# A recurrent token mixer: the receptance product on float32r halves in place of fp16 halves

**Profiler page.** The page is one execution under the profiler, slowest core; times in us unless marked ns, Lnnn a source line. Parts: engine busy times, 40 slices in busy tenths (PEclk is TensorE's granted clock), DMA queues, the critical chain, the costliest instruction groups (busy, mean ns, idle before and its releaser), DMA issues. The chain is left out here.

```text
span 998.7 us, 15710 instructions
## 1 busy us (share of the span) xinstructions
PE 903.7 (90%) x4620; PEld 446.2 (45%) x4684; DVE 938.4 (94%) x1264; ACT 720.9 (72%) x1171; POOL 847.4 (85%) x782
## 2 busy tenths in 40 slices
PE   2678999999999999999999999999999999999997
PEld 2344444444444444444444444444444444444543
DVE  5799999999999999999999999999999999999972
ACT  3377777777777777777777777777787777777862
POOL 1247989989889898988989988899898989989986
PEclk8779999999999999999999999999999999999999
DMA  9001222222222222212222122221222222221111
GB/s 325 12 1 53 75 64 77 72 74 74 67 78 65 74 74 66 81 63 74 74 69 76 65 74 74 74 74 63 74 74 74 74 63 74 73 74 43 43 43 53
DMA packets 40580, 71.57 MB, mean 72 GB/s; under 512 B 5744, under 2 KB 5744, under 8 KB 40560
## 3 DMA queue, kind: packets, MB, share of 16 engines
q1 hardware_dynamic: 40560, 71.33, 21.6%
HBM read 37.75 MB, written 33.55 MB: 71 GB/s over the span
## 5 line engine op out<-in xcount | busy, mean ns | idle before, releaser
L713 POOL TENSOR_TENSOR gate<-gate 128x512 f32<-128x512 f32 x128 | 202.6, 1583 | 74.0 <-ACT gate L458 74.0
L304 PE MATMUL R_ps<-wr_hi,r_hi 128*128 128x512 f16 x512 | 195.3, 381 | 53.2 <-ACT gate L417 53.2
L724 POOL TENSOR_TENSOR gate<-gate 128x512 f32<-128x512 f32 x127 | 213.6, 1682 | 0.6
L717 POOL TENSOR_TENSOR r_lo<-r,r_hi 128x512 f16<-128x512 f32 x128 | 188.7, 1474 | 23.8 <-ACT r_hi L394 16.2
L304 PE MATMUL VO_ps<-wvo_hi,v_hi 128*128 128x512 f16 x512 | 194.1, 379 | 0.0
L305 PE MATMUL R_ps<-wr_lo,r_hi 128*128 128x512 f16 x512 | 194.0, 379 | 0.0
L306 PE MATMUL R_ps<-wr_hi,r_lo 128*128 128x512 f16 x512 | 194.0, 379 | 0.0
L305 PE MATMUL VO_ps<-wvo_lo,v_hi 128*128 128x512 f16 x512 | 194.0, 379 | 0.0
L306 PE MATMUL VO_ps<-wvo_hi,v_lo 128*128 128x512 f16 x512 | 194.0, 379 | 0.0
L582 DVE SCALAR_TENSOR_TENSOR v<-state,bmix,tv 128x512 f32<-128x512 f32 x128 | 181.8, 1420 | 0.0
L726 POOL TENSOR_TENSOR x_sb<-x_sb,gate 128x512 f32<-128x512 f32 x127 | 161.4, 1271 | 10.0
(11 more groups left out here) (120 smaller groups left out, 1375.3 us busy)
## 6 DMA issues: line engine op xcount, KB each, us to landing
x_sb<-in_L_attn_x_dram SPq DMA_DIRECT2D x128, 256.0 KB, 2.6
out_dram<-x_sb SPq DMA_DIRECT2D x128, 256.0 KB, 2.0
gate<-in_L_attn_Wr_dram SPq DMA_DIRECT2D x1, 1024.0 KB, 6.3
gate<-in_L_attn_Wo_dram SPq DMA_DIRECT2D x1, 1024.0 KB, 8.4
wv_in<-in_L_attn_Wv_dram SPq DMA_DIRECT2D x1, 1024.0 KB, 10.9
rhs_in<-in_L_ffn_rhs_dram SPq DMA_DIRECT2D x1, 1024.0 KB, 12.6
mix<-n_L_attn_time_mix_v_dram SPq DMA_DIRECT2D x1, 2.0 KB, 3.5
mix<-n_L_attn_time_mix_r_dram SPq DMA_DIRECT2D x1, 2.0 KB, 3.3
```

The source lines that it names most:

```text
L304: pe.matmul(bank[:, :], hi[:, g, c, cols], w_hi[:, c, :], start=(c == 0), stop=False)
L713: pool.tensor_tensor(sf[:, r % 2, :], sf[:, r % 2, :], f1[:, r % 2, :], ALU.mult).then_inc(silu_done, 1)
L717: pool.tensor_tensor(r_lo[:, g, c, :], r32[:, p, :], r_hi[:, g, c, :], ALU.subtract).then_inc(r_lo_done, 1)
L724: pool.tensor_tensor(sf[:, r % 2, :], sf[:, r % 2, :], p2[:, r % 2, :], ALU.mult).then_inc(prod_done, 1)
```

**Starting point.**

- Time, median of 3 runs: 999.16 us (997.09 to 1000.72)
- Span of the profiled execution: 998.7 us
- TensorE matmul busy: 903.7 us (90%)
- TensorE weight load busy: 446.2 us (45%)
- VectorE busy: 938.4 us (94%)
- ScalarE busy: 720.9 us (72%)
- GpSimd busy: 847.4 us (85%)
- HBM traffic: 71 GB/s over the span
- Mean granted TensorE clock: 0.984 of full

**Task.**

```python
def layernorm(x, eps=1e-5):
    m, v = mean(x, -1), var(x, -1)
    return (x - m) / sqrt(v + eps)

xn = layernorm(x)                                   # x: (8, 2048, 512) float32
d = exp(-exp(time_decay))                           # per channel
state[t + 1] = xn[t] + state[t] * d; prev[t] = state[t]
v_in = xn * mix_v + prev * (1 - mix_v)
r_in = xn * mix_r + prev * (1 - mix_r)
s = sigmoid(r_in @ Wr.T) * ((v_in @ Wv.T) @ Wo.T)
# int8 product: rows of xn and columns of rhs scaled by absmax / 127, rounded
g = silu(int8_matmul(xn, rhs) * lhs_scale * rhs_scale)
out = x + s * g
```

**Patch.** The upper and lower halves of r and of Wr become float32r (four bytes) in place of fp16. Wr is no longer scaled by a power of two of its maximum, so the reduction of its maximum, the maximum over partitions and the steps behind it go away, and the sigmoid reads the bank without a scale. To make room, the ring of the integer rows qT is halved and the transposed Wo takes the place of the loaded Wr. The scaling of the product of Wv and Wo stays.

```diff
--- before.py
+++ after.py
...
@@ -84,9 +85,9 @@
         r32 = sb("r32", [P, 2, GTOK])
         v_hi = sb("v_hi", [P, 2, HC, GTOK], F16)
         v_lo = sb("v_lo", [P, 2, HC, GTOK], F16)
-        r_hi = sb("r_hi", [P, 2, HC, GTOK], F16)
-        r_lo = sb("r_lo", [P, 2, HC, GTOK], F16)
-        qT = sb("qT", [P, 2 * GT, HC * P], BF16)
+        r_hi = sb("r_hi", [P, 2, HC, GTOK], F32R)
+        r_lo = sb("r_lo", [P, 2, HC, GTOK], F32R)
+        qT = sb("qT", [P, GT, HC * P], BF16)
         gate = sb("gate", [P, 8, H])
         f1 = gate[:, 0:2, :]
         sf = gate[:, 2:4, :]
@@ -94,8 +95,8 @@
         p2 = gate[:, 6:8, :]
         wvo_hi = sb("wvo_hi", [P, HC, H], F16)
         wvo_lo = sb("wvo_lo", [P, HC, H], F16)
-        wr_hi = sb("wr_hi", [P, HC, H], F16)
-        wr_lo = sb("wr_lo", [P, HC, H], F16)
+        wr_hi = sb("wr_hi", [P, HC, H], F32R)
+        wr_lo = sb("wr_lo", [P, HC, H], F32R)
         wq = sb("wq", [P, HC, H], BF16)
         rscale = sb("rscale", [P, H])
         ident = sb("ident", [P, P])
@@ -119,19 +120,19 @@
         amix = sb("amix", [P, 2, HC])
         bmix = sb("bmix", [P, 2, HC])
 
-        wmax = sb("wmax", [P, 5])
-        wall = sb("wall", [P, 5])
-        wbound = sb("wbound", [P, 2])
-        wpow = sb("wpow", [P, 2])
-        wrec = sb("wrec", [P, 2])
-        wscale = sb("wscale", [P, 2])
-        wback = sb("wback", [P, 2])
-        wrow = sb("wrow", [P, 2, HC])
+        wmax = sb("wmax", [P, 3])
+        wall = sb("wall", [P, 3])
+        wbound = sb("wbound", [P, 1])
+        wpow = sb("wpow", [P, 1])
+        wrec = sb("wrec", [P, 1])
+        wscale = sb("wscale", [P, 1])
+        wback = sb("wback", [P, 1])
+        wrow = sb("wrow", [P, HC])
 
         wo_in, wr_in = gate[:, 0:HC, :], gate[:, HC:2 * HC, :]
         wv_in = sb("wv_in", [P, HC, H])
         rhs_in = sb("rhs_in", [P, HC, H])
-        woT = sb("woT", [P, HC, H])
+        woT = wr_in
         colmax = sb("colmax", [P, H])
         rinv = sb("rinv", [P, H])
         colscale = sb("colscale", [P, HC])
...
@@ -312,7 +313,7 @@
                 wait(pe, q_done, u + 2)
                 wait(pe, f1_done, u + 1)
                 for c in range(HC):
-                    last = pe.matmul(F_ps[:, :], qT[:, (r + 1) % (2 * GT), c * P:(c + 1) * P], wq[:, c, :],
+                    last = pe.matmul(F_ps[:, :], qT[:, (r + 1) % GT, c * P:(c + 1) * P], wq[:, c, :],
                                      start=(c == 0), stop=(c == HC - 1))
                 last.then_inc(F_done, 1)
 
@@ -365,10 +366,10 @@
                     act.wait_ge(consts_ready, 1)
                     act.activation(early_sigmoid[:, :], zero[:, :], ACT.Sigmoid)
                 if u == -5:
-                    act.wait_ge(wr_scale_ready, 1)
+                    act.wait_ge(mix_ready, 1)
                     for c in range(HC):
                         act.wait_ge(wr_turned, c + 1)
-                        act.activation(wr_hi[:, c, :], wr_banks[c][:, :], ACT.Copy, scale=wrow[:, 1, c:c + 1]).then_inc(wr_hi_ready, 1)
+                        act.activation(wr_hi[:, c, :], wr_banks[c][:, :], ACT.Copy, scale=cinv[:, 1, c:c + 1]).then_inc(wr_hi_ready, 1)
 
             def halve_wvo(u):
                 if u == -2:
...
@@ -397,7 +398,7 @@
 
             def integers(u, r):
                 wait(act, yT_done, u + 4)
-                act.activation(qT[:, (r + 3) % (2 * GT), :], YT_ps.bitcast(I16), ACT.Identity,
+                act.activation(qT[:, (r + 3) % GT, :], YT_ps.bitcast(I16), ACT.Identity,
                                bias=neg_base[:, 0:1]).then_inc(q_done, 1)
 
             def normalise(u, r):
@@ -414,7 +415,7 @@
 
             def receptance(u, r):
                 wait(act, R_done, u + 2)
-                act.activation(sr[:, (r + 1) % 2, :], R_ps[:, :], ACT.Sigmoid, scale=wback[:, 1:2]).then_inc(sr_done, 1)
+                act.activation(sr[:, (r + 1) % 2, :], R_ps[:, :], ACT.Sigmoid).then_inc(sr_done, 1)
 
             def slot(u, r):
                 if filling(u):
@@ -486,15 +487,14 @@
 
                 return dve.tensor_reduce(wmax[:, at:at + 1], w.rearrange("p c n -> p (c n)"), AX_X, ALU.max, apply_absolute_value=True)
 
-            def weight_scale(m, done):
-
-                one = slice(m, m + 1)
-                then(dve.tensor_scalar(wpow[:, one], wbound[:, one], 1e-30, None, ALU.max))
-                then(dve.tensor_scalar(wpow[:, one].bitcast(I32), wpow[:, one].bitcast(I32), EXPONENT, None, ALU.bitwise_and))
-                then(dve.reciprocal(wrec[:, one], wpow[:, one]))
-                dve.tensor_scalar(wback[:, one], wpow[:, one], 2.0 ** -14, None, ALU.mult)
-                then(dve.tensor_scalar(wscale[:, one], wrec[:, one], 2.0 ** 14, None, ALU.mult))
-                dve.tensor_scalar(wrow[:, m, :], cinv[:, m, :], wscale[:, one], None, ALU.mult).then_inc(done, 1)
+            def weight_scale(done):
+
+                then(dve.tensor_scalar(wpow[:, :], wbound[:, :], 1e-30, None, ALU.max))
+                then(dve.tensor_scalar(wpow[:, :].bitcast(I32), wpow[:, :].bitcast(I32), EXPONENT, None, ALU.bitwise_and))
+                then(dve.reciprocal(wrec[:, :], wpow[:, :]))
+                dve.tensor_scalar(wback[:, :], wpow[:, :], 2.0 ** -14, None, ALU.mult)
+                then(dve.tensor_scalar(wscale[:, :], wrec[:, :], 2.0 ** 14, None, ALU.mult))
+                dve.tensor_scalar(wrow[:, :], cinv[:, 0, :], wscale[:, :], None, ALU.mult).then_inc(done, 1)
 
             def lower_half(lo, bank, hi, scale, c, hi_ready, ready):
                 dve.wait_ge(hi_ready, c + 1)
@@ -515,22 +515,16 @@
                     dve.tensor_tensor(amix[:, :, :], mix[:, :, :], cpow[:, :, :], ALU.mult)
                     dve.tensor_tensor(bmix[:, :, :], omix[:, :, :], cpow[:, :, :], ALU.mult).then_inc(mix_ready, 1)
 
-                    dve.tensor_reduce(wmax[:, 1:2], cinv[:, 1, :], AX_X, ALU.max)
-                    dve.tensor_reduce(wmax[:, 2:3], cinv[:, 0, :], AX_X, ALU.max)
-                    dve.wait_ge(wr_loaded, 16)
-                    largest(wr_in, 0).then_inc(wr_max, 1)
+                    dve.tensor_reduce(wmax[:, 0:1], cinv[:, 0, :], AX_X, ALU.max)
                 if u == -8:
-                    dve.wait_ge(wr_max_all, 1)
-                    then(dve.tensor_tensor(wbound[:, 1:2], wall[:, 0:1], wall[:, 1:2], ALU.mult))
-                    weight_scale(1, wr_scale_ready)
                     dve.wait_ge(wo_loaded, 16)
-                    largest(wo_in, 3)
+                    largest(wo_in, 1)
                 for at, c in ((-5, 0), (-5, 1), (-4, 2), (-4, 3)):
                     if u == at:
-                        lower_half(wr_lo[:, c, :], wr_banks[c], wr_hi[:, c, :], wrow[:, 1, c:c + 1], c, wr_hi_ready, wr_ready)
+                        lower_half(wr_lo[:, c, :], wr_banks[c], wr_hi[:, c, :].bitcast(F32), cinv[:, 1, c:c + 1], c, wr_hi_ready, wr_ready)
                 if u == -5:
                     dve.wait_ge(wv_loaded, 16)
-                    largest(wv_in[:, :, :], 4).then_inc(wvo_max, 1)
+                    largest(wv_in[:, :, :], 2).then_inc(wvo_max, 1)
                 if u == -4:
                     dve.wait_ge(rhs_loaded, 16)
 
@@ -539,10 +533,10 @@
                 if u == -3:
 
                     dve.wait_ge(wvo_max_all, 1)
-                    then(dve.scalar_tensor_tensor(out=wbound[:, 0:1], in0=wall[:, 3:4], scalar=float(H), in1=wall[:, 4:5],
+                    then(dve.scalar_tensor_tensor(out=wbound[:, :], in0=wall[:, 1:2], scalar=float(H), in1=wall[:, 2:3],
                                                   op0=ALU.mult, op1=ALU.mult))
-                    then(dve.tensor_tensor(wbound[:, 0:1], wbound[:, 0:1], wall[:, 2:3], ALU.mult))
-                    weight_scale(0, wvo_scale_ready)
+                    then(dve.tensor_tensor(wbound[:, :], wbound[:, :], wall[:, 0:1], ALU.mult))
+                    weight_scale(wvo_scale_ready)
 
                     dve.wait_ge(colmax_turned, 1)
                     then(dve.tensor_reduce(colscale[:, :], R_ps[:, :].rearrange("p (c k) -> p c k", k=P), AX_X, ALU.max))
...
@@ -690,10 +684,8 @@
                 pool.memset(state[:, c, 0:1], 0.0).then_inc(carry_done, 1)
 
             def prepare(u):
-                if u == -9:
-                    over_partitions(wall[:, 0:3], wmax[:, 0:3], wr_max, wr_max_all)
                 if u == -5:
-                    over_partitions(wall[:, 3:5], wmax[:, 3:5], wvo_max, wvo_max_all)
+                    over_partitions(wall[:, :], wmax[:, :], wvo_max, wvo_max_all)
                 if u == -2:
                     pool.wait_ge(rinv_ready, 1)
                     for c in (0, 1):
@@ -714,7 +706,7 @@
                 if live(u, 5):
                     c, g, p = (r + 5) % GT, ((r + 5) // GT) % 2, (r + 5) % 2
                     wait(pool, r_hi_done, u + 6)
-                    pool.tensor_tensor(r_lo[:, g, c, :], r32[:, p, :], r_hi[:, g, c, :], ALU.subtract).then_inc(r_lo_done, 1)
```

(12 more changed lines are left out.)

**Estimate beforehand.** The prediction took VectorE as the fullest engine in the steady state, with TensorE close behind. From 999.2 us, minus 5 us in the fill and plus 1 us in the steady state gave 995 us, range 984 to 1,015.

**After the run.** The kernel now needs 0.86% more time.

The changed kernel takes 1,007.5 us (median of 3 runs, 1,006.97 to 1,007.97) against 999.16 us: a ratio of 1.0086, 95% interval 1.0066 to 1.0106. It is slower by 8.3 us. The profiled execution has a span of 1,005.2 us.

A forecast was written before the change was run, and what follows sets the result against it.

The forecast's parts named there:

- 0.12 us more fits in the 29.9 us that GpSimd waits in 55 tiles: Loop, GpSimd's subtraction writing four bytes: 1600 ns against 1479 ns, the extra absorbed by waits of 0.54 us per tile.
- VectorE is the fullest engine, at 196.25 us busy of 200.: Steady state: VectorE is busiest, TensorE close behind with 186.35 us; a trifle may come back through VectorE.
- float32r as one pass at the rate of the halves: nothing is added: TensorE's 12 receptance matmuls per tile: still 0.215 us apart, 0.19 us weight loads hidden; the largest assumption.
- The strongest way to slower: Receptance matmuls: float32r streams at 0.43 us, 2.6 us more per tile less 0.46 us gap, plus 273 us; one in eight.
- The fill gains 5 us: Fill: the 6.36 us wait for Wr's maximum and 2.29 us reduction vanish; about half of some 9 us kept.

**Why the prediction was wrong.**

**The outcome.** 995 us was forecast, 4 us faster than before, and 1,007.5 us measured, 8.3 us slower than the 999.16 us before. The main cause is that GpSimd's subtraction r_lo = r32 - r_hi, the lower half of r, now reads r_hi with four bytes, takes about 0.12 us longer, and stands in the ring of instructions that sets the time of a tile. With the float32r tiles of r written but no float32r matmul the kernel took 1,005.3 us, against 993.31 us with fp16 tiles and the rest of the change kept. With no float32r matmul and r_hi too back in fp16 it took 992.94 us, and with r_hi in four bytes but the subtraction cut to 464 of 512 columns 994.58 us.

**The step that failed: "0.12 us more fits in the 29.9 us that GpSimd waits in 55 tiles".** The loop was to lose 0 to 1 us and lost about 12, because the slack was not there. The size of 0.12 us was met, but by luck: the prediction laid it to the four-byte store of the result, and with r_lo alone stored in four bytes the subtraction is as long as in fp16 (1,462 against 1,461 ns). The read of r_hi is what lengthens it. This is the ring in the kernel after, for one tile (start, duration, engine):

```profile
512.13 1.28 POOL L718 TENSOR_TENSOR x_sb<-x_sb,gate 128x512 f32<-128x512 f32 x1
...
513.50 0.63 ACT L459 ACTIVATE gate<-gate 128x512 f32<-128x512 f32 x1 [0.83 <-POOL x_sb L718]
514.09 0.75 DVE L574 SCALAR_TENSOR_TENSOR r<-state,bmix,tr 128x512 f32<-128x512 f32 x1
514.21 1.77 POOL L705 TENSOR_TENSOR gate<-gate 128x512 f32<-128x512 f32 x1 [0.65 <-ACT gate L459]
514.76 1.77 DVE L576 SCALAR_TENSOR_TENSOR v<-state,bmix,tv 128x512 f32<-128x512 f32 x1
...
515.94 1.72 POOL L709 TENSOR_TENSOR r_lo<-r,r_hi 128x512 fp32r<-128x512 f32 x1
...
517.21 0.99 DVE L582 TENSOR_TENSOR v_lo<-v,v_hi 128x512 f16<-128x512 f32 x1
...
517.62 1.74 POOL L716 TENSOR_TENSOR gate<-gate 128x512 f32<-128x512 f32 x1
...
519.44 1.30 POOL L718 TENSOR_TENSOR x_sb<-x_sb,gate 128x512 f32<-128x512 f32 x1
```

GpSimd ends a tile's output (L718). ScalarE's sigmoid of the next tile (L459) waits for that, by its wait on out_done, and GpSimd's first product (L705) waits for the sigmoid. So the idle time "<-ACT gate L459" before L705 is no spare time: it is the way from GpSimd to ScalarE and back, and a longer r_lo hardly shrinks it: between 300 and 700 us it is 28.1 us in 55 tiles with fp16 tiles and 25.8 us in 54 in the kernel after, 0.51 and 0.48 us each. From one L718 to the next are 7.31 us here. A tile of the same kind in the kernel with fp16 tiles:

```profile
506.62 1.27 POOL L718 TENSOR_TENSOR x_sb<-x_sb,gate 128x512 f32<-128x512 f32 x1
...
507.99 0.63 ACT L459 ACTIVATE gate<-gate 128x512 f32<-128x512 f32 x1 [0.69 <-POOL x_sb L718]
...
508.70 1.79 POOL L705 TENSOR_TENSOR gate<-gate 128x512 f32<-128x512 f32 x1 [0.65 <-ACT gate L459]
509.27 1.76 DVE L576 SCALAR_TENSOR_TENSOR v<-state,bmix,tv 128x512 f32<-128x512 f32 x1
...
510.45 1.60 POOL L709 TENSOR_TENSOR r_lo<-r,r_hi 128x512 f16<-128x512 f32 x1
...
511.72 0.88 DVE L582 TENSOR_TENSOR v_lo<-v,v_hi 128x512 f16<-128x512 f32 x1
512.02 1.72 POOL L716 TENSOR_TENSOR gate<-gate 128x512 f32<-128x512 f32 x1
...
513.82 1.27 POOL L718 TENSOR_TENSOR x_sb<-x_sb,gate 128x512 f32<-128x512 f32 x1
```

Here it is 7.20 us. The difference is 0.11 us, and r_lo alone is 1.72 - 1.60 = 0.12 us longer. Not every tile is of this kind: in one of four, GpSimd runs its small row statistics while ScalarE takes the sigmoid, and in one of four r_lo waits 0.34 us for r_hi. But between 300 and 700 us all four kinds are 0.11 to 0.12 us longer in the kernel after. Over some 120 tiles that makes 13 to 14 us; the runs gave 12.0 us.

**"VectorE is the fullest engine, at 196.25 us busy of 200."** So it is recorded, but part of it is waiting inside an instruction. In the kernel with fp16 tiles VectorE's v_lo, the lower half of v, ends at 512.60 us, 0.55 us after r_lo (512.05 us). In the kernel after the ends are 518.20 and 517.66 us, 0.54 us apart. The code gives v_lo no wait on r_lo, yet between 300 and 700 us it ends 0.53 to 0.56 us behind it in every tile of both kernels, whether it starts 0.2, 0.6 or 1.27 us after it. In most tiles v stands in the same way behind L705; it takes 1.77 us there, where r (L574), the same operation just ahead of it, takes 0.75 us. GpSimd waits likewise: in the tile after, L705, L709 and L716 take 1.77, 1.72 and 1.74 us, and each of them takes 1.26 to 1.30 us where VectorE has no two-input instruction beside it. The Trainium skill, "SBUF — State Buffer", section "Who interferes with whom", says that a VectorE instruction with two SBUF inputs contends with a GpSimd instruction that reads SBUF, because its second input comes through the read interface that the two engines share, and it calls the shared pair of ports an exclusive lock. By that rule v_lo's 1,175 ns is the longer subtraction seen from the other side and no second cost, and the constant 0.53 to 0.56 us in these traces agrees.

**"float32r as one pass at the rate of the halves: nothing is added" was nearly right in its effect.** The pass is 7% longer, 0.231 us against 0.2155 us, and the first matmul of a product stands 0.33 us ahead of the second (0.23 us in fp16), so that the 12 matmuls take 0.27 us more per tile. In the loop TensorE's gap ahead of the receptance product took it. With float32r matmuls but fp16 tiles of r that gap is 14.4 us in 400 us, against 25.8 us with fp16 matmuls, while the tiles come at the same pace. That kernel took 995.5 us, 2.2 us over the one with fp16 matmuls, and in the profiled executions 1.8 us stood in the last six tiles. The strongest way to slower, a pass of 0.43 us and 1,270 us, did not come.

**"The fill gains 5 us" was somewhat low.** The wait of 6.36 us for the maximum of Wr and the reduction of 2.29 us ahead of it went away, as forecast, with a few small steps. About half of these 9 us was forecast to be kept. With the rest of the change but fp16 tiles, the kernel took 993.31 us against 999.84 us: 6.5 us. The first tile left at 73.45 us in place of 81.66 us, so 8.2 us of the 9 were kept there.

Together, from the runs: -6.5 (fill) + 12.0 (four-byte tiles of r) + 2.2 (matmuls) = +7.7 us, against +8.3 us measured. The last two, 14.2 us, are the whole distance from 993.31 to 1,007.5 us. What was left of the fill's 8.2 us by the end of the loop, and why the step with fp16 tiles is 0.008 us over the step before (7.228 against 7.220 us), stays open.

**What to carry to other kernels.**

Before an engine's idle time is counted as room, follow its releaser one step further: if that one waited for the same engine, the idle time can be part of a ring, and a longer instruction in it adds to the time nearly in full, as 0.12 us per tile did here. Where VectorE's two-input instructions run beside GpSimd, compare each with its shortest time in the trace (0.75 against 1.77 us here); the excess is waiting, and what shortens GpSimd's instruction, as the two-byte input did here, shortens both (v_lo from 0.99 to 0.88 us). A change of type is priced for every engine that reads the tile, not only for the one it is meant for.

**What the runs showed of the hardware.**

GpSimd's subtraction in the filling slots, with r_hi in fp16 and r_lo in float32r, and then with both in float32r:

```profile
37.18 1.15 POOL L709 TENSOR_TENSOR r_lo<-r,r_hi 128x512 fp32r<-128x512 f32 x1 [7.22 <-issue]
```

```profile
40.92 1.27 POOL L709 TENSOR_TENSOR r_lo<-r,r_hi 128x512 fp32r<-128x512 f32 x1 [1.61 <-ACT r_hi L395]
```

- GpSimd's two-input subtraction of 128x512 takes 1.15 to 1.16 us without a two-input VectorE instruction beside it when one input is fp16, and about 1.27 us when both have four bytes. The output's width made no difference: with r_lo in float32r and r_hi in fp16 it was 1.15 to 1.16 us, with both in float32r 1.25 to 1.28 us. The Trainium skill, "GPSIMD Engine Reference", section "3.1 Elementwise — side-by-side cycle accounting", puts the time of a two-input tensor_tensor down to the reading of two inputs over time-shared read ports. That the read width counts here and the write width does not is in line with it.
- A float32r matmul of 512 columns starts 0.231 us after the last, one of 256 columns 0.119 us, both in stretches with a granted clock of 1.00: 0.45 to 0.46 ns per column against 0.42 ns in fp16 (0.2155 us for 512). The float32r weight load is shown as 187 to 196 ns (97 to 98 ns in fp16), and even at a distance of 0.119 us it does not hold the matmuls apart.
- In the filling slots of the kernel before, a float32 matmul of 512 columns is recorded as two passes of 0.43 to 0.45 us; float32r takes one of 0.231 us.
- ScalarE's sigmoid of a 128x512 PSUM bank took 0.68 us with its scale read from a tile (the kernel before) and 0.59 us without a scale (every kernel with Wr unscaled).
